# Scan stage of a decoder layer: GpSimd's key norm and key remainder, and the key transposes, change places in their queues

## The edit

GpSimd, in each step of the scan: rk of the tile before goes ahead of the first dBx product of the next step (it stood between the first and the second). The remainder `k_low` of bank 0 no longer opens the next step; it goes between the third and the fourth dBx product of this one, so one product earlier. In the sync engine's queue the transpose of bank 1 now precedes that of bank 0 in each tile from 1 on. For tile 1 the two transposes stand among the reloads of B (after the first and after the second), where they stood behind the fourth reload of B and behind the first of C. Work and data are the same.

```diff
             turn_k(0, 0)
             turn_k(0, 1)
-            for c in range(NCH):
-                next_b(c)
+            next_b(0)
+            turn_k(1, 1)
+            next_b(1)
             turn_k(1, 0)
+            next_b(2)
+            next_b(3)
             next_c(0)
-            turn_k(1, 1)
             next_c(1)
             next_c(2)
             next_c(3)
             for j in range(2, CT - 1):
+                turn_k(j, 1)
                 turn_k(j, 0)
-                turn_k(j, 1)
...
             rk_of(0)
             ahead(1, 2, 3)
             for j in range(1, STEPS):
-                if j > 1:
-                    k_low(j - 2)
                 if j < STEPS - 1:
                     u_of(j + 1)
-                ahead(j + 1, 0)
                 if j > 1:
                     rk_of(j - 1)
-                ahead(j + 1, 1)
+                ahead(j + 1, 0, 1)
                 pair_add(j)
                 if j == 2:
                     split(5)
                 if j == 6:
                     ln_rstd(0)
-                ahead(j + 1, 2, 3)
-            k_low(CT - 2)
+                ahead(j + 1, 2)
+                k_low(j - 1)
+                ahead(j + 1, 3)
             rk_of(CT - 1)
```

## What the kernel has to compute

```python
def ssm(x, A_log, D, x_proj_w, dt_proj_w, dt_proj_b):
    A = -exp(A_log)                                   # 512 x 16
    dt_in, B, C = split(x @ x_proj_w.T, (16, 16, 16))
    dt = softplus(dt_in @ dt_proj_w.T + dt_proj_b)
    h[t] = exp(dt[t] * A) * h[t-1] + dt[t] * B[t] * x[t]   # per channel, 16 states
    return (h * C).sum(states) + D * x

def xattn(lat, ctx, Wq, Wk, Wv, Wo, qw, kw):
    kv = concat([ctx, lat])                           # 768 keys per batch
    q = rms_norm(lat @ Wq, qw)                        # 32 heads of 128
    k = rms_norm(kv @ Wk, kw); v = kv @ Wv            # 8 heads of 128
    return softmax(q @ k.T / sqrt(128)) @ v @ Wo

def ffn(x, Wg, bg, We, be):
    top = top_k(x @ Wg + bg, 2)
    return mean over top of relu(x @ We[e] + be[e])

x = layernorm(x + ssm(x)); x = layernorm(x + xattn(x, ctx)); x = layernorm(x + ffn(x))
```

## Where the time went without the edit

| | before |
|---|---|
| time, median of 3 runs | 803.12 us (802.12 to 803.8) |
| profiled execution: time, span | 802.14 us, 800.3 us |
| TensorE matmul busy, whole span | 742.8 us (93%) |
| VectorE, ScalarE, GpSimd busy | 585.7, 480.5, 384.0 us |
| 60 to 80 us: PE, DVE, ACT, POOL busy; TensorE clock granted | 18.66, 18.99, 13.64, 19.68 us; 1.00 |
| 80 to 100 us: the same | 16.16, 15.40, 14.87, 18.38 us; 0.83 |
| 100 to 120 us: the same | 18.50, 19.02, 16.95, 17.89 us; 1.00 |
| 120 to 140 us: the same | 18.84, 19.19, 16.36, 18.10 us; 1.00 |
| 180 to 200 us, behind the scan: the same | 19.71, 8.71, 10.51, 9.78 us; 1.00 |

### Its profile

How to read it: one execution, slowest core, us unless ns; L and a number is a source line. 1 busy time by engine, 2 the same in 40 slices (tenths; PEclk the granted TensorE clock), 3 DMA queues, 4 the chain that set the end, 5 groups by cost and what they waited for, 6 DMA issues and landing times.

```text
span 800.3 us, 14897 instructions
## 1 busy us (share of the span) xinstructions
PE 742.8 (93%) x5576; PEld 464.3 (58%) x5576; DVE 585.7 (73%) x969; ACT 480.5 (60%) x1082; POOL 384.0 (48%) x346
## 2 busy tenths in 40 slices
PE   5489899999998999999999999999999998889995
PEld 2155555665446666676765766766666666544442
DVE  4989799984246886776876876876877868367665
ACT  4876788765456775675775774765766757223221
POOL 2799989934205325315315324432452354057781
PEclk8699899999999999999999999999999999999998
DMA  7802621225346988697686886984985887712211
GB/s 227 363 1 53 159 79 27 28 53 132 54 111 159 145 180 159 121 177 144 139 159 126 158 170 115 177 163 92 193 162 102 171 170 143 160 53 72 93 45 52
DMA packets 246452, 101.85 MB, mean 127 GB/s; under 512 B 230048, under 2 KB 230112, under 8 KB 245488
## 3 DMA queue, kind: packets, MB, share of 16 engines
q1 hardware_dynamic: 244432, 100.76, 58.4%
q10 hardware_dynamic: 1952, 0.19, 0.2%
HBM read 43.18 MB, written 1.11 MB: 55 GB/s over the span
## 4 chain that ended last, share of the span: by engine, by line
PE 40%; DVE 20%; ACT 7%; issue 3%; DMA 1%; POOL 0%; POOLq 0%; DVEq 0%; ACTq 0%
PE SR L1462 9%; PE POG L1314 9%; DVE mx L1012 7%; PE POG L1355 6%; PE POG L1291 5%; DVE RA L992 4%; PE SR L1329 4%; DVE RB L992 2%; DVE negb L1023 2%; PE SR L1334 2%; PE SR L1300 2%; ACT RB L753 2%; ACT RA L725 2%; DVE RA L981 2%; ACT RA L722 1%
## 5 line engine op out<-in xcount | busy, mean ns | idle before, releaser
L753 ACT ACTIVATE RB<-SR,negb,cq 128x768 f32<-128x768 f32 x128 | 126.7, 990 | 132.4 <-DVE negb L1023 130.5
L498 POOL TENSOR_TENSOR cq<-ssq,half 128x4 f32<-128x4 f32 x32 | 33.2, 1038 | 228.9 <-DVE ssq L986 228.9
L435 POOL TENSOR_TENSOR RB<-RB 128x512 f16<-128x512 f32 x96 | 136.7, 1424 | 8.0
L1012 DVE TENSOR_REDUCE mx<-SR 128x1 f32<-128x768 f32 x128 | 121.4, 948 | 0.0
L1355 PE MATMUL POG<-RA,RB 128*128 128x128 f16 x768 | 106.0, 220 | 0.0
L1329 PE MATMUL SR<-kTc,RA 128*128 128x512 f16 x384 | 104.4, 381 | 0.9 <-ACT RB L753 0.9
L1355 PE MATMUL POG<-RA,Vc_hi 128*128 128x128 f16 x1024 | 92.9, 220 | 7.0 <-DMA RA<-RB 3.0
L433 POOL TENSOR_SCALAR RB<-RB 128x512 f16<-128x512 f32 x96 | 65.2, 679 | 53.5 <-PE POG L1314 39.4
L1355 PEld LDWEIGHTS POG<-RA,Vc_hi 128*128 128x128 f16 x1024 | 72.7, 98 | 24.9 <-issue 7.4
L1462 PE MATMUL SR<-RB 128*128 128x512 f16 x384 | 83.5, 379 | 2.8 <-DVE RB L927 1.7
L1291 PE MATMUL POG<-RB 128*128 128x512 f16 x360 | 82.6, 379 | 0.0
(11 more groups left out here) (147 smaller groups left out, 1311.9 us busy)
## 6 DMA issues: line engine op xcount, KB each, us to landing
RB<-wa SPq DMA_DIRECT2D x48, 256.0 KB, 3.8
RB<-wb SPq DMA_DIRECT2D x48, 256.0 KB, 3.7
RB<-scratch SPq DMA_DIRECT2D x16, 512.0 KB, 5.7
kTc<-pieces SPq DMA_DIRECT2D x4, 1024.0 KB, 8.8
RA<-be SPq DMA_DIRECT2D x1, 2048.0 KB, 7.6
RB<-xT SPq DMA_DIRECT2D x4, 256.0 KB, 3.9
Vc_hi<-pieces SPq DMA_DIRECT2D x1, 1024.0 KB, 18.0
RB<-pieces SPq DMA_DIRECT2D x1, 1024.0 KB, 19.9
```

The costliest lines, as they stand in the source:

```text
L435: last = pool.tensor_tensor(w[1][:, c, :], f[:, c, :], w[0][:, c, :], ALU.subtract)
L753: act.activation(Pb[s % RING], ring(ph + s)[0], ACT.Exp, scale=cq[:, h, t:t + 1], bias=negb[:, s:s + 1], accum_out=lsum[:, s:s + 1]).then_ ...
L1012: dve.reduce_max(mx[:, s:s + 1], ring(ph + s)[0], AX.X).then_inc(S["mx_done"], 1)
```

## A guess before measuring

The scan stage was taken as bound by VectorE and TensorE together. Of VectorE's 6.7 us idle time some 0.7 would stay: 803.1 - 6.0 = 797.1 us, between 795.2 and 800.6 us.

## On the chip

Run time went down by 0.52%.

The changed kernel takes 798.8 us (median of 10 runs, 796.37 to 801.67); the kernel before took 802.48 us in 10 runs beside it. The ratio is 0.9948, 95% interval 0.9933 to 0.9964: faster by about half a per cent, 4.2 us by the ratio. The granted clock over the whole program, which the trace gives as a share of full speed, lay between 0.971 and 0.981 in the ten runs of the changed kernel, 0.981 in the profiled one and 0.975 in the profiled one of before. As the ten times spread over 5 us too, two profiled executions can differ by a microsecond or two without a cause in the code. The profiled execution took 798.9 us (span 797.1) where that of before took 802.14 us (span 800.3).

What follows compares the result with a forecast made beforehand.

Steps and rivals of the forecast that it cites:

- rk comes 3.2 us earlier: Scan step 2: with rk ahead of the first dBx product (3.22 us) on GpSimd, rk comes about 3.2 us earlier.
- the wait falls to about 2 us, and so short a gap no longer brings slow matmuls: TensorE, step 2: idle falls from 5.18 to about 2 us; slow matmuls probably vanish, another 2.0 us (7.34 - 5.35).
- the stage's end moves only as far as VectorE does: Scan's end: TensorE enters the last tile right after VectorE's product (0.16 us wait), so only VectorE's 6.7 us idle counts.
- 0.7 us of VectorE's idle time will stay: VectorE in the scan: some 0.7 of 6.7 us idle stays, as GpSimd is saturated in steps 2 and 3.
- the remainder moves one product earlier and so has the transposes landed in time: GpSimd: key remainder one product earlier, paid back at once; transposes land before the earlier high part needs them.
- the work behind the scan moves as a block: After the scan: the work is TensorE's and shifts as a block, within the 6.0 us total saving.
- The way to the other side: GpSimd: rk waiting for squares delays VectorE's scans 0.6 us in each of six steps, about 806 us; slower: 0.04.

## Afterwards

### Why the prediction was right, and which of its terms were mis-sized

**The main cause.** The kernel became 0.52% faster because GpSimd's key norm rk no longer waits behind a dBx product in the scan's step 2, and because the transposes of the tile before are done by the time ScalarE can use rk. The first shows in one number: with rk put back in step 2 alone, everything else as changed, the ratio was 0.9992 and the stretch from TensorE's key blocks of step 1 to the attention's first query block ("the stretch" below) was 170.13 us, against 165.63 us with the full change and 170.24 us before. The second: with the full change but the old order of the sync engine's queue the kernel was 0.47% slower than before (stretch 172.75 us), as ScalarE then stood 4.31 and 2.56 us for two transposes. rk alone made it 0.17% slower; the other parts without rk made no difference (0.9995).

The time is gained on VectorE, whose waits became 4.4 us shorter, 3.9 us of it in two places. In step 2 it no longer waits for the keys' scaled high part (1.87 us before). In step 3 it waits 0.84 and not 2.83 us for the values' high part, which ScalarE writes once TensorE is through with the key blocks of step 2; in the profiled executions their 24 matmuls took 5.35 and not 7.34 us. The second gain thus comes with the granted clock. In five of the six other kernels that wait was longer than 0.84 us by as much as the 24 matmuls were slow: with rk alone it was 2.53 us behind 7.04 us of matmuls, twice, with rk put back in step 2 alone 3.38 us behind 7.89, and with the remainder put back 3.60 us behind 8.12. The sixth is the one with VectorE's split moved, told below.

**Direction and size.** Forecast were 797.1 us, between 795.2 and 800.6; measured were 798.8 us. The forecast saving was 6.0 us, the measured one 4.2 by the ratio; 1.6 us of the difference are idle time of VectorE that stayed (below). The path was in the main that of the forecast, though the order of the queue, which the gain needs, was no part of it: the long wait of TensorE in step 2 (5.18 us) fell, and what counted was how far VectorE moved.

**Step "rk comes 3.2 us earlier": mis-sized, 2.2 us.** The forecast took the 3.22 us of the dBx product ahead of rk as rk's gain. But that product normally takes 2.36 us; here it was held up for 0.86 us, and the hold-up did not go away with it. It passed to whatever GpSimd ran at that moment, now rk's first instruction, which took 1.05 us and not 0.20. The cause is VectorE's split of two staged context tiles into high and low parts, which reads two operands in SBUF, one fp32 and one fp16. Before (first line) it began just ahead of the dBx product of 73.64 us; after (second line) it ran until 74.50 us, and GpSimd's instruction of 73.51 us ended at 74.56:

```profile
73.33 1.32 DVE L829 TENSOR_TENSOR RA<-RB,RA 128x1024 f16<-128x1024 f32 x1
```

```profile
72.98 1.52 DVE L829 TENSOR_TENSOR RA<-RB,RA 128x1024 f16<-128x1024 f32 x1
```

With the split moved behind the next quarter, rk's instruction took 0.20 us, TensorE's wait fell from 2.95 to 2.09 us, and the GpSimd operation that now met the split took 3.33 us in place of 2.35. In two kernels whose split began at 71.4 to 71.7 us, the instruction ahead of rk was the one held up (1.58 and 1.59 us in place of 0.73). The Trainium skill, page "SBUF — State Buffer", section "SBUF: two separate sides", says that a VectorE operation with two SBUF inputs and a GpSimd operation that reads SBUF exclude each other on a shared pair of ports: the one that starts first has it for its whole length. The trace agrees, with the 1.05 against 0.20 us.

**Step "the wait falls to about 2 us, and so short a gap no longer brings slow matmuls": half right.** The wait fell to 2.95 us, and in the profiled run the matmuls did run at full clock: 5.35 us in place of 7.34. But the length of the gap alone does not decide it. With the split moved, the gap was shorter, 2.09 us, and the granted clock fell to 0.50 behind it all the same, which is 1.2 of 2.4 GHz, and the 24 matmuls took 7.00 us. The stretch was still the same within 0.1 us, as VectorE was 2.3 us later itself by then (a wait of 1.35 us and a split of 2.65 us) and had no wait behind these matmuls. That is not so in general: in the other five kernels slow matmuls lengthened a wait of VectorE, as told above. How often the clock falls in step 2 of the changed kernel is not known, as the trace is of one execution.

**Step "the stage's end moves only as far as VectorE does": borne out.** VectorE's idle time from 60 to 176 us fell from 6.7 to 2.3 us, 4.4 us less, and the stretch became 4.61 us shorter. TensorE waited for VectorE's product ahead of the last step, 0.70 us where it had been 0.16. The kernel with rk put back in step 2 alone shows it from the other side: TensorE's waits of steps 3 to 5 were gone there, VectorE's still came to 6.7 us, and the time was that of before.

**Step "0.7 us of VectorE's idle time will stay": mis-sized, 2.3 us stayed.** Two waits of 0.84 us for the values' high part and two of 0.24 and 0.38 us for the decays. GpSimd is busy 19.7 of 20 us in each stretch from 60 to 120 us, so rk of step 3 can't come before 92.19 us; ScalarE idles 2.1 us for it and TensorE 1.49 us, where it had been 1.05. The later waits of TensorE closed in steps 4 and 5 and stayed in step 6 (0.64 us).

**Step "the remainder moves one product earlier and so has the transposes landed in time": true of the outcome, wrong in its main reason, and without a price.** No transpose was waited for in the changed kernel. But it was above all the new order in the queue that did it, of which the forecast said nothing: with rk and the remainder early and the old order, the kernel was slower than before. The order is worth 6.7 to 7.1 us of the stretch (172.75 against 165.63; the lower figure is counted from VectorE's scan). With the remainder put back instead, ScalarE stood 0.63 us for one transpose, the ratio was 0.9974 and the stretch 167.48 us, 1.9 us more; the price of the remainder itself stays open, as in that execution the 24 matmuls of step 2 took 8.12 and not 5.35 us, which would be enough to explain the 1.9 us. A queue that issues in program order holds every later entry while one waits for its semaphore: the transposes of tile 1 stood behind four reloads of B that wait for one dBx product each, and one of them, ready at 78.9 us, was issued at 92.71. That cost next to nothing as long as rk was late too (one wait of 0.2 us before). The Trainium skill, page "DMA: Bandwidth & Descriptors", section "Anatomy of one DMA — SWDGE (gpsimd) path", says that a semaphore wait happens on the issuing sequencer ahead of dispatch and not in the DMA engines. The trace agrees: tile 1's transposes are issued at 90.81 and 92.71 us with the old order and at 79.97 and 88.94 us with the new.

**Step "the work behind the scan moves as a block": in the profiled pair missed by 1.7 us; over all runs the record shows no such loss.** Over ten runs each the saving was 4.2 us, close to the 4.61 us of the stretch. In the profiled pair the attention's first query block starts 4.96 us earlier and the experts' long run of matmuls 3.24 us earlier (715.46 against 718.70). A loss of about that size can be seen at the attention's start, where the granted clock fell. In the kernel before, and then in the changed one (us; TensorE busy and its count; granted clock; DMA share; GB/s):

```profile
254.00:256.00 2.00, 2.00 (x17) 0.79 0.06 12
256.00:258.00 2.00, 2.00 (x17) 0.50 0.00 0
258.00:260.00 2.00, 2.00 (x24) 0.86 1.04 200
```

```profile
260.00:262.00 2.00, 2.00 (x21) 0.76 1.22 253
262.00:264.00 2.00, 2.00 (x7) 0.50 1.04 193
264.00:266.00 2.00, 2.00 (x9) 0.88 0.41 85
```

Both have one such spell at the attention's start. Before, it fell mainly on products with the values, and a wait of 1.86 us for a transfer came soon behind, which may have taken up the delay; after, it fell on scores and on a query block, whose 12 matmuls took 3.59 us and not 2.75:

```profile
262.79 3.59 PE L1291 MATMUL POG<-RB 128*128 128x512 f16 x12
```

That block, with the scores just ahead of it, took 1.8 us more than at full clock (0.84 for the block, 0.94 for six matmuls of scores). The 1.7 us are no more than executions differ by: the stretch from the query block to the experts took 486.30 us before, 488.02 after, and 486.1 to 490.7 us in the other six kernels, whose code there is the same.

**The way to the other side** (about 806 us; six times 0.6 us on top of 803.1 is rather 806.7), dBx products that come too late since rk waits for ScalarE's squares at the head of GpSimd's step, did not happen. GpSimd waited 1.95 and 0.63 us for the squares in steps 6 and 7, and VectorE never waited for a product there.

### What to carry to other kernels

Before moving work earlier, list everything that its consumer waits for, the transfers in an in-order queue too, and ask when each would be there at the new time: here one wait hid a second one that was worth about 7 us, and moving the first alone cost 0.17%. A duration that is longer than the same instruction's usual one (3.22 us against 2.36) holds somebody else's delay, which stays when the instruction is moved away. And where two engines are both nearly full, count the gain by the idle time of the one that the stage's end waits for (6.7 to 2.3 us on VectorE), not by the larger waits of the other. But ask what that engine's waits stand behind: 2.0 of the 4.4 us that VectorE gained were TensorE's slow matmuls, passed on through ScalarE.

### What the runs showed of the hardware that was not expected

- A VectorE operation on two SBUF operands (128x1024, one fp32, one fp16) and GpSimd operations hold each other up, both ways. A GpSimd instruction of 0.20 us took 1.05 us beside it, one of 2.35 us took 3.33. The VectorE operation took 1.21 us where no GpSimd operation ran as it began, 1.32 before, 1.52 after, and 2.65 where it began during one GpSimd operation and the next was held behind it.
- The granted clock fell to half behind a TensorE gap of 2.09 us in one kernel and did not behind one of 2.95 us in another, with nearly the same work ahead of both. In the other kernels it fell behind gaps of 2.56, 3.49 and 3.80 us (24 matmuls in 7.04, 8.12 and 7.04 us) and not behind one of 3.09 us (5.35 us). The Trainium skill, page "TensorE: Matmul & The Clock Gate", section "What's actually happening", says that the number of slow matmuls at a kernel's start varies from run to run with the gate's phase. The mixed outcome of the gaps here would fit such a phase; no run here shows the phase itself.
- A transposing DMA that was issued among reloads of broadcast rows took up to 6.5 us to land, where the quickest took 3.0.
